# A transformer block on one core: weight maxima, GpSimd's weight passes and the second half in another order

**Profiler page.** One profiled execution on the slowest core, in us unless ns is written; L12 is line 12 of the kernel. 1 busy time (PEld: TensorE's weight loads), 2 busy tenths in 40 slices (PEclk: granted clock), 3 DMA queues, 4 the chain that ended last, 5 costly groups with the idle time before them and its releaser, 6 DMA issues.

```text
span 72.5 us, 1531 instructions
## 1 busy us (share of the span) xinstructions
PE 65.9 (91%) x541; PEld 50.6 (70%) x543; DVE 53.5 (74%) x129; ACT 39.6 (55%) x76; POOL 33.8 (47%) x82
## 2 busy tenths in 40 slices
PE   2999999999798999999799899999998899899940
PEld 1268888787497999999588696879566364476720
DVE  0055075669782999969996989995996799969970
ACT  3369912859348226526166139634455659999500
POOL 7100399252850059799800399008947681233000
PEclk9999999999999999999999999999999999999999
DMA  0899999999500069919899900390000000000044
GB/s 3 254 414 383 374 352 382 359 405 433 240 5 0 9 135 257 257 36 187 212 228 117 209 12 9 67 213 9 0 0 0 0 9 0 0 0 0 0 171 163
DMA packets 8935, 10.70 MB, mean 148 GB/s; under 512 B 4704, under 2 KB 7520, under 8 KB 8672
## 3 DMA queue, kind: packets, MB, share of 16 engines
q1 hardware_dynamic: 8784, 10.57, 49.4%
q10 hardware_dynamic: 144, 0.04, 0.4%
HBM read 6.53 MB, written 0.61 MB: 98 GB/s over the span
## 4 chain that ended last, share of the span: by engine, by line
PE 42%; DVE 11%; ACT 10%; issue 3%; DVEq 0%; ACTq 0%
PE ps L991 17%; ACT rotT L657 8%; PE ps L1046 7%; PE ps L1081 6%; PE ps L1062 4%; PE ps L1255 4%; DVE y L962 3%; DVE h L812 2%; PE ps L1072 1%; DVE mxh L840 1%; PE ps L1104 1%; ACT xn L546 1%; DVE fr L918 1%; DVE stats L819 1%; DVE mv L825 1%
## 5 line engine op out<-in xcount | busy, mean ns | idle before, releaser
L998 PE MATMUL ps<-fr,xraw 128*128 128x256 f32 (+1 forms) x36 | 8.4, 379 | 0.0
L983 PE MATMUL ps<-filler 128*128 128x512 bf16 x21 | 6.8, 451 | 1.6 <-POOL filler L366 1.3
L385 POOL TENSOR_TENSOR rstd<-veps,minus_half 128x1 f32<-128x1 f32 (+2 forms) x9 | 5.5, 611 | 5.0 <-DVE veps L694 4.1
L774 DVE TENSOR_TENSOR rot<-act_qk,trig 128x592 f32<-128x592 f32 x8 | 6.0, 785 | 1.6 <-ACT act_qk L565 1.6
L998 PEld LDWEIGHTS ps<-fr,xraw 128*128 128x128 f32 (+1 forms) x36 | 6.2, 177 | 1.1
L657 ACT ACTIVATE rotT<-ps,deq_relu 128x592 f32<-128x592 f32 x8 | 6.0, 853 | 1.3 <-DVE hmx L931 1.3
L998 PE MATMUL ps<-fr 128*128 128x256 f32 x24 | 6.4, 431 | 0.1
L385 POOL TENSOR_TENSOR rrms<-rms,minus_half 128x1 f32<-128x1 f32 x5 | 2.7, 549 | 8.1 <-DVE rms L803 4.3
L998 PEld LDWEIGHTS ps<-fr 128*128 128x128 f32 x24 | 5.1, 219 | 1.9 <-DMA fr<-front 1.2
L789 DVE TENSOR_TENSOR em<-ps,mask 111x888 f32<-111x888 f32 (+1 forms) x6 | 5.8, 972 | 0.3 <-PE ps L1046 0.2
L686 DVE SCALAR_TENSOR_TENSOR h<-small,ps 128x256 f32<-128x256 f32 (+1 forms) x5 | 2.4, 479 | 4.9 <-PE ps L998 4.9
(11 more groups left out here) (135 smaller groups left out, 154.2 us busy)
## 6 DMA issues: line engine op xcount, KB each, us to landing
rotT<-rot SPq DMA_DIRECT2D x8, 296.0 KB, 4.1
wq<-w_qkvu SPq DMA_DIRECT2D x2, 512.0 KB, 9.1
w1s<-w SPq DMA_DIRECT2D x1, 1024.0 KB, 12.0
w2s<-w SPq DMA_DIRECT2D x1, 1024.0 KB, 14.1
fr<-front SPq DMA_DIRECT2D x1, 768.0 KB, 6.0
xraw<-patches SPq DMA_DIRECT2D x2, 384.0 KB, 6.8
out<-y SPq DMA_DIRECT2D x4, 148.0 KB, 1.8
fr<-front SPq DMA_DIRECT2D x1, 512.0 KB, 4.1
```

The costliest lines, as they stand in the source:

```text
L385: return nc.gpsimd.tensor_tensor(dst, src, minus_half[0:n, 0:dst.shape[1]], ALU.pow)
L774: V.tensor_tensor(rot[:, x, cs, :, hf * HN:(hf + 1) * HN].rearrange("p k (b n) -> p k b n", n=N), act_qk[:, x, :, :].rearrange("p k (b n) ...
L983: nc.tensor.matmul(ps[:, bank, :], filler[:, 0:P], filler[:, :], start=True, stop=True)
L998: last = nc.tensor.matmul(ps[0:n, acc_bank("tok", i), 0:D], x_k(i, k), wtok_k(k), start=k == 0, stop=k == KF - 1)
```

**Old kernel.**

- median of 3 runs: 74.12 us (74.06 to 74.37)
- the profiled execution: 74.31 us, span 72.5 us
- busy: TensorE / VectorE / ScalarE / Pool: 65.9 / 53.5 / 39.6 / 33.8 us
- granted TensorE clock: full in every slice
- chain that ended last, by engine: PE 42%, DVE 11%, ACT 10%

**Computes.**

```python
def _srmsnorm(y): return y * rsqrt(mean(square(y), -1) + 1e-6)

h = patches(x) @ W                                  # (16, 36, 256), 768 values a patch
h = concat([cls_tok, h], axis=1)                    # (16, 37, 256): 592 tokens
# attention on layernorm(h)
q, k, v, u = split(layernorm(h) @ qkvu_w.T + qkvu_b, 4)   # 8 heads of 32
q, k = lrpe(silu(q), theta), lrpe(silu(k), theta)   # concat(x cos(th n), x sin(th n))
energy = (q @ k.T) * exp(slope_rate * tril)
out = u * _srmsnorm(energy @ v)
h = h + out @ out_w.T + out_b
# feed-forward on layernorm(h), weights quantised to int8 per row, inputs to uint8 per tensor
#   s = max(x)/255;  q = clip(round(x/s), 0, 255);   s_w = max|w|, per row, /127
f = relu(quant_linear(layernorm(h), w1, b1))        # 1024 hidden
h = h + quant_linear(f, w2, b2)
```

**Change tried.** VectorE: half of the maxima of w1 now stands ahead of the first rotation, the first row of w2 ahead of the second half's rotations, and the two small sums-of-squares operations go to ScalarE. Pool: the weight passes begin once all eight rotations are done. TensorE: each of the two last LN1 transposes stands one product later; the u products of the second half, the products for the sums of squares and the LN2 transposes are in another order, and the buffer banks with them. First barrier: tiles 0 to 3 now give their maxima through Pool, with tile 4 alone by the product with a diagonal, where tiles 3 and 4 went that way; the range read behind it falls from 336 to 208 columns; VectorE normalises tile 4 and ScalarE tile 3, where it was the other way round. The fillers around the barrier go from 14 to 11.

```diff
+        late_bank = {("v", 1, 2): 0, ("u", 1, 0): 1, ("u", 1, 1): 0, ("ssq", 0): 4, ("out", 0): 1, ("ssq", 1): 0,
+                     ("out", 1): 0, ("ssq", 2): 4, ("out", 2): 1, ("ssq", 3): 5, ("out", 3): 0,
+                     ("ssq", 4): 6, ("out", 4): 7, ("ln2", 0): 2, ("ln2", 1): 3, ("ln2", 2): 4, ("ln2", 3): 1,
+                     ("ln2", 4): 5}
+        acc_order += list(late_bank)
...
-            scale_weights(0)
-            rms_scale(0)
-            scale_weights(1)
-            def ln2_moves(i, calls):
+            def ln2_scale(i):
                 n = tok(i)
-                pool.wait_ge(ln2_rstd, calls)
+                pool.wait_ge(ln2_veps, i + 1)
+                inv_sqrt(rstd2[0:n, i:i + 1], veps2[0:n, i:i + 1], n).then_inc(ln2_rstd, 1)
+
+            def ln2_moves(i):
+                n = tok(i)
+                pool.wait_ge(ln2_rstd, i + 1)
                 nc.gpsimd.tensor_scalar(shift2[0:n, i:i + 1], mv2[0:n, i, 0:1], rstd2[0:n, i:i + 1], -1.0,
                                         ALU.mult, ALU.mult).then_inc(ln2_shift, 1)
 
+            pool.wait_ge(rot_done, 8)
+            scale_weights(0, 0, FT)
+            rms_scale(0)
+            scale_weights(1, 0, KD)
             rms_scale(1)
-            ln2_scale(0, 1)
-            ln2_moves(0, 1)
+            ln2_scale(0)
+            ln2_moves(0)
+            ln2_scale(1)
+            ln2_moves(1)
...
             rms_scale(2)
-            ln2_scale(1, 2)
-            ln2_moves(1, 2)
             rms_scale(3)
             rms_scale(4)
-            ln2_scale(2, 3)
-            ln2_moves(2, 3)
...
+            ln2_scale(2)
+            ln2_moves(2)
+            ln2_scale(3)
+            ln2_moves(3)
+            pool.wait_ge(mxh_done, TT - 1)
+            nc.gpsimd.tensor_tensor(mx1[:, 0:TT - 1], mxh[:, 0:TT - 1], mv2[:, 0:TT - 1, 0],
                                     ALU.subtract).then_inc(mx1_step, 1)
             pool.wait_ge(mx1_step, 1)
-            nc.gpsimd.tensor_tensor(mx1[:, 0:TT - 2], mx1[:, 0:TT - 2], rstd2[:, 0:TT - 2],
+            nc.gpsimd.tensor_tensor(mx1[:, 0:TT - 1], mx1[:, 0:TT - 1], rstd2[:, 0:TT - 1],
                                     ALU.mult).then_inc(mx1_step, 1)
-            ln2_scale(3, TT)
-            ln2_moves(4, 4)
+            ln2_scale(4)
 
...
-            def weights_round(a):
+                act.wait_ge(wround_done[a], (c + 1) * rows)
+                cut = slice(c * rows, (c + 1) * rows)
...
+            silu(0, 0, 0)
             xT_high(3)
-            silu(0, 0, 0)
+            silu(0, 0, 1)
             ln1_apply(4)
-            silu(0, 0, 1)
             silu(1, 0, 0)
+            silu(1, 0, 1)
             xT_high(4)
-            silu(1, 0, 1)
             gate(0, 0)
             silu(0, 1, 0)
             silu(0, 1, 1)
             gate(0, 1)
             silu(1, 1, 0)
             silu(1, 1, 1)
-            weights_round(0)
+            gate(1, 0)
             squares(0)
             squares(1)
-            gate(1, 0)
+            gate(1, 1)
             squares(2)
-            gate(1, 1)
-            weights_round(1)
-            ln2_apply(0)
+            rms_square(0)
+            weights_round(0, 0)
+            rms_square(1)
+            weights_round(0, 1)
+            weights_round(1, 0)
             squares(3)
-            xh_out(0)
+            weights_round(1, 1)
             squares(4)
             rms_square(2)
+            ln2_apply(0)
             squares(5)
             rms_square(3)
             rms_square(4)
             ln2_apply(1)
+            ln2_apply(2)
+            xh_out(0)
             xh_out(1)
-            ln2_apply(2)
             xh_out(2)
-            act.wait_ge(centre_done, 1)
-            nc.scalar.activation(diag1[:, 0, :], ident, ACT.Identity, scale=centre[:, 0:1]).then_inc(diag1_act, 1)
-            ln2_apply(4)
+            ln2_apply(3)
+            n = tok(TT - 1)
+            act.wait_ge(ln2_mv, TT)
+            nc.scalar.activation(mean_diag[0:n, 0:n], ident[0:n, 0:n], ACT.Identity,
+                                 scale=mv2[0:n, TT - 1, 0:1]).then_inc(mean_diag_done, 1)
             xh_out(3)
             xh_out(4)
...
+            weight_max(0, 0, FT // 2)
             rotate(0, 0)
             xT_low(4)
             rotate(0, 1)
             dve.wait_ge(row_late_in, 16)
             for p in range(HG):
                 values(0, p)
-            weight_max(0, 0, FT)
+            weight_max(0, FT // 2, FT)
             weight_scales(0)
+            weight_max(1, 0, 1)
             rotate(1, 0)
             values(1, 0)
             values(1, 1)
@@ -863,14 +869,11 @@
             gated(0)
             mask_scores(2)
             gated(1)
-            weight_max(1, 0, 1)
+            weight_max(1, 1, KD)
             gated(2)
-            rms_stat(0)
-            weight_max(1, 1, KD)
             weight_scales(1)
             residual(0)
             mask_scores(3)
-            rms_stat(1)
             ln2_stats(0)
             mask_scores(4)
             residual(1)
@@ -880,29 +883,27 @@
             ln2_stats(1)
             ln2_max(0)
             gated(5)
-            ln2_max(1)
             residual(2)
             ln2_stats(2)
+            ln2_max(1)
             residual(3)
-            ln2_sums(3)
-            ln2_max(2)
+            ln2_stats(3)
+            ln2_max(2, 3)
             residual(4)
-            ln2_sums(4)
-            ln2_moments(3)
-            ln2_moments(4)
-            ln2_eps(3, TT)
-            ln2_max(3, 4)
-
+            ln2_stats(4)
+            ln2_max(4)
+
+            n = tok(TT - 1)
+            dve.wait_ge(mean_diag_done, 1)
             dve.wait_ge(mxh_done, TT)
-            V.tensor_tensor(centre[:, :], mxh[:, TT - 2:TT], mv2[:, TT - 2:TT, 0], ALU.subtract).then_inc(centre_done, 1)
+            V.scalar_tensor_tensor(out=max_diag[0:n, 0:n], in0=ident[0:n, 0:n], scalar=mxh[0:n, TT - 1:TT],
+                                   in1=mean_diag[0:n, 0:n], op0=ALU.mult, op1=ALU.subtract).then_inc(max_diag_done, 1)
+            dve.wait_ge(consts_set, CONSTS)
             dve.wait_ge(mx1_step, 2)
             V.reduce_max(gm[:, 0, 0:1], mx1[:, :], AX_X).then_inc(mx_done, 1)
-            dve.wait_ge(centre_done, 1)
-            n = tok(TT - 1)
-            V.tensor_scalar(diag1[0:n, 1, 0:n], ident[0:n, 0:n], centre[0:n, 1:2], None, ALU.mult).then_inc(diag1_dve, 1)
+            ln2_apply(4)
             dve.wait_ge(wsum_done, 1)
             V.tensor_scalar(zero_q[:, 0:FT], ps[:, WSUM_BANK, 0:FT], Q_ZERO, MAGIC, ALU.mult, ALU.add).then_inc(zero_q_dve, 1)
-            ln2_apply(3)
...
+                if what in score_bank_free:
+                    pe.wait_ge(em_done, score_bank_free[what])
+                elif what in mix_bank_free:
+                    pe.wait_ge(sq_done, mix_bank_free[what])
...
+                if p == 4:
+                    pe.wait_ge(acc_read_act, read_value("ssq", 0))
...
-                pe.wait_ge(*((xn2_act, 1), (xn2_act, 2), (xn2_act, 3), (xn2_dve, 1), (xn2_act, 4))[i])
+                pe.wait_ge(*((xn2_act, 1), (xn2_act, 2), (xn2_act, 3), (xn2_act, 4), (xn2_dve, 1))[i])
...
+                if a == 0:
+                    n = tok(TT - 1)
+                    pe.wait_ge(ln2_rstd, TT)
+                    pe.wait_ge(max_diag_done, 1)
+                    nc.tensor.matmul(ps[:, bank, P:P + n], rstd2[0:n, TT - 1:TT].to_broadcast([n, P]), max_diag[0:n, 0:n],
+                                     start=True, stop=True)
                 pe.wait_ge(mx_done, a + 1)
-                last = nc.tensor.transpose(ps[:, bank, 0:P], gm[:, a, 0:1].to_broadcast([P, P]), ident)
-                if a == 0:
-                    pe.wait_ge(ln2_rstd, 4)
-                    pe.wait_ge(diag1_act, 1)
-                    nc.tensor.matmul(ps[:, bank, P:2 * P], rstd2[:, TT - 2:TT - 1].to_broadcast([P, P]), diag1[:, 0, :],
-                                     start=True, stop=True)
-                    pe.wait_ge(diag1_dve, 1)
-                    n = tok(TT - 1)
-                    last = nc.tensor.matmul(ps[:, bank, 2 * P:2 * P + n], rstd2[0:n, TT - 1:TT].to_broadcast([n, P]),
-                                            diag1[0:n, 1, 0:n], start=True, stop=True)
-                last.then_inc(mx_spread, 1)
+                nc.tensor.transpose(ps[:, bank, 0:P], gm[:, a, 0:1].to_broadcast([P, P]), ident).then_inc(mx_spread, 1)
...
+            channel_proj("q", 0, 0)
             transpose_ln1(3)
-            channel_proj("q", 0, 0)
             channel_proj("q", 0, 1)
             channel_proj("k", 0, 0)
+            channel_proj("k", 0, 1)
             transpose_ln1(4)
-            channel_proj("k", 0, 1)
...
@@ -1183,14 +1182,15 @@
             scores(0)
             scores(1)
             value_proj(1, 2)
+            channel_proj("u", 1, 0)
             mix(0)
             scores(2)
             mix(1)
-            channel_proj("u", 1, 0)
+            channel_proj("u", 1, 1)
             mix(2)
```

(129 more changed lines are left out.)

5 lines of the change are left out of this document (removed).

**Predicted.** TensorE was taken to bound the kernel to 49.76 us, then VectorE up to the barrier. Terms 0.7 + 0.9 + 0.9 - 0.6 + 0.5 gave 2.4 us, 2.1 counted: 72.0 us, range 71.2 to 73.3.

**After the run.** Faster: a run takes 2.6% less time than it did.

The changed kernel took 72.53 us in the median, beside 74.25 us of the kernel before; the ratio of the two is 0.974, with a 95% interval of 0.969 to 0.979, which is 1.95 us of 74.25. Measured once more later it gave 0.973 (0.965 to 0.982). One of the four executions of the changed kernel, of 75.06 us, was a slow one and is left out of the ratio. The span of the profiled execution went from 72.5 to 70.3 us.

A forecast was written before the change was run, and what follows sets the result against it.

The forecast's parts named there:

- LN1 transposes one product later: First stretch, TensorE: waits of 0.41 and about 0.35 us at two LN1 transposes go, 0.6 to 0.75 us gained.
- a new wait: Whole sum: an in-order engine will find a new wait, so 2.1 of 2.4 us were counted.
- Both u products earlier: TensorE before tile 0's output product: waits of 0.41 and about 0.55 us fall away, about 0.9 us gained.
- A w2 maximum off VectorE's way and Pool's passes behind the rotations: Second stretch: 1.21 us maximum moves into idle time, Pool's passes shrink from 5.8 to about 3.8 us; 0.9 us summed.
- the 1.6 us that were said to be carried on: TensorE's early gain reaches VectorE's residual of tile 2, which comes 1.5 to 2.5 us earlier than 49.76.
- The longer VectorE list up to the barrier against the shorter barrier: Third stretch, from tile 2's residual: VectorE's longer list costs 0.6 us, the shorter barrier returns some 0.5 to 0.7.
- The strongest way to the other side: Pool's passes stay at 5.8 us, delaying sum-of-squares roots; VectorE's longer list costs 0.9 us: 75.0 us; slower given 0.05.

**Why the prediction came true in the time and not in all its steps.**

The forecast was 72.0 us, range 71.2 to 73.3; measured were 72.53 us, 1.95 us less than before by the ratio of 0.974 (0.969 to 0.979). Times within the kernel are counted below from TensorE's last embedding piece, up to which TensorE's list is the same in both kernels, and in single executions: one of the kernel before, two of the changed one.

The main cause: TensorE's list, which sets the pace up to about 39 us, lost its stalls, 0.41 and 0.19 us ahead of two LN1 transposes, 0.41 us ahead of the first mix and 0.26 us ahead of the first output product. Counted from the last embedding piece, the second half's first scores product starts at 22.20 us instead of 23.64, which is 1.44 of the 1.69 us that the traces show up to the first feed-forward product. This only works because a 1.21 us weight maximum now stands ahead of the first rotation: with that one operation put back alone, the kernel had a ratio of 0.993 (0.989 to 0.997) beside 0.973 for the changed kernel measured with it, and three quarters of the gain were lost.

- **LN1 transposes one product later, forecast 0.6 to 0.75 us.** Right in kind. TensorE's waits of 0.41 and 0.19 us went away, the first scores product came 0.56 us earlier in one execution and 0.13 us in another, and with the old order put back alone both waits returned (0.38 and 0.23 us), at a ratio of 0.988 (0.982 to 0.994). The size stays open between 0.2 and 1.1 us: part of it turns into a wait for the DMA that brings the rotated q and k, 0.17 us in the one execution and 0.60 us in the other. The forecast took 0.3 us off for a new wait, but did not name this one.
- **Both u products earlier, to end a wait for the first masked scores (0.41 us) and one for the last u product to be read (0.55), forecast 0.9 us.** The time was gained, 0.88 us from the first scores of the first half to those of the second; the reason given was not what ended the waits. With the u products back in their old places the trace, of that kernel's fastest execution, lagged by 0.07 us and neither stall returned (ratio 0.982, 0.975 to 0.990, which does not part it from the changed kernel). The wait ahead of the first output product came from a PSUM bank (a buffer that products are written to) shared with the last u product, and the new bank list ended it: in that trace the output product started at 38.05 us, before the read of the u product at 38.25. Also, TensorE had been idle there for 0.26 us, not 0.55; by the start times about 0.3 us was gained at this place and nearly 0.6 ahead of the first mix, so that the sum fits better than its two parts. The 0.4 us wait for the first mask has two covers, the u product in front of it and rotations that end sooner: with all of the first half put back it was there again, 0.37 us.
- **A w2 maximum off VectorE's way and Pool's passes behind the rotations, forecast 0.9 us as the gain carried on.** This step failed. The 0.9 us stood in the sum without a working of its own, on top of the 1.6 us that were said to be carried on. Pool's eight passes did shrink, as forecast, from 5.81 to 3.68 us of Pool's time, but neither that nor the maximum lay on the path: VectorE now idles 1.19 us ahead of the residual of tile 0. With the whole weight work put back the kernel lost nearly everything (ratio 0.996, 0.992 to 0.999), yet 0.97 of its 1.29 us of lag is there at the first scores and comes from a 1.19 us wait of TensorE that was over before Pool's passes and the w2 maxima began.
- **What stood in its place.** ScalarE's silus, which make the rotations' input, were moved forward with the LN1 transposes, and so the first rotations would start just as Pool begins the shift of the last LN1 tile. That one-column operation then takes 1.48 us instead of 0.26, and TensorE waits 1.19 us for the tile. The maximum ahead of the rotations lets the shift pass. The forecast had neither this collision nor a price for the maximum's place. In the kernel before there was no such collision (its shift took 0.26 us and ended 1.1 us ahead of the first rotation), so that the maximum in its new place mainly keeps what the reorder brought.
- **The longer VectorE list up to the barrier against the shorter barrier, forecast -0.6 and +0.5 us.** Right in size: from the residual of tile 2 to the first feed-forward product both kernels take 7.58 us, with VectorE's list up to its last maximum 0.47 us longer and the rest 0.47 us shorter. But the chain that ended last no longer goes by VectorE there, which the forecast held to be the limit; it goes by Pool's last root, ScalarE and the LN2 transposes. The second half as a whole, kept alone with the first half put back, was worth 0.56 us (ratio 0.993, 0.988 to 0.997). In its trace 0.43 us of that is there at the second half's first scores, with no wait ahead of the first output product, and 0.26 us more at the residual of tile 2, whose sum of squares now stands ahead of the last mix; that this order is the cause of the 0.26 us was not tried alone.
- **The strongest way to the other side, 75.0 us by Pool's passes holding back the roots.** It did not come: the passes ended at 36.7 us, and Pool started on the first root at 39.3 us, after 2.6 us of idle time.

So the time came out near in part by luck. The terms sum to 2.4 us, of which 2.1 were counted; the traces show 0.56 + 0.88 + 0.25 + 0 = 1.69 us. Where 0.9 us stood for the weight work there are 0.25 us, and these stay with the weight work put back, so they belong to the second half. And the collision, which would have cost 1.00 us at the first scores, was kept away by an operation (half of w1's maxima ahead of the first rotation) whose place the forecast did not price.

**What to carry to other kernels.**

Where a list is reordered so that an engine gets its work sooner, look at what the other engines do at the new start time: here an earlier start of VectorE's two-input multiplies would have cost 1.00 us at the first scores, where the reorder brought 0.56, and an independent operation with one input, put in front, saved it. A stall ahead of a product can come from its bank as well as from its place in the list; ask which buffer the named releaser freed before crediting the order. Parts of such a change stand in for each other or need each other, so undo them one by one and all together, since either alone would have misled here (the weight work put back alone gave 0.996 of the kernel before, all three parts of the first half together 0.993).

**What the runs showed of the hardware.**

A Pool operation on one column (80x1) took 0.26 us beside VectorE's TENSOR_REDUCE of w1, and 1.48 and 1.49 us when it started 0.01 to 0.03 us behind a pair of rotations, TENSOR_TENSOR with both inputs in SBUF; it ended within 0.05 us of the pair (1.46 us). The passes over w1 show the like: in the kernel before the two that ran into rotations took 1.51 and 1.59 us, and behind the rotations all eight took 472 to 488 ns, beside mask multiplies that read one input from PSUM. The multiplies themselves lost less: the last rotation pair took 1.62 us among Pool's passes and 1.45 us without. By the Trainium skill, page "SBUF — State Buffer", section "Who interferes with whom", "a DVE instruction with two SBUF inputs contends with a GpSimd instruction that reads SBUF", while tensor_reduce on trn2 never does; the traces agree on both, with 1.48 us against 0.26. What was not expected is that a pair of multiplies held the small operation to its end, and not only for the first of them.
